# A decoder layer on one core: the router's chain cut in two steps on VectorE, and new orders of work for all engines

### What is the reference?

```python
x = x + rwkv(layernorm(x))          # mixing: key, value, receptance, a scan over the tokens
x = x + cross_attention(layernorm(x), ctx)   # 16 heads of 8 channels, 77 keys of 96 channels
x = x + experts(layernorm(x))       # 8 experts, 128 -> 512 -> 128, all computed

# in experts: the gate of each token and expert, by 25 steps of bisection in the reference
logits = xt @ Wr + br
gates = entmax_bisect(logits)       # p = max(X/2 - tau, 0)**2, tau so that sum(p) = 1
gates = where(gates > 1e-9, gates, 0)
h = relu(einsum('td,edf->etf', xt, W1) + b1)
y = einsum('etf,efd->etd', h, W2) + b2
out = einsum('etd,te->td', y, gates)
```

### Which lines change?

VectorE's step `support` ends after the sums of the support (`moments`). What followed it is a step of its own, `spread`, with its own place in VectorE's list. GpSimd's step that takes the square root gets its place under the name `spread`. The places of nearly all steps on all five engines are new. The numbers of steps and their instructions are the same otherwise.

```diff
-EXPERTS = ("router", "support", "gates", "store")
+EXPERTS = ("router", "support", "spread", "gates", "store")
...
     "gpsimd": {
...
-        "support": (46, 71, 116, 163, 207),
+        "spread": (45, 74, 118, 167, 207),
...
     "tensor": {
-        "turn0": (0, 5, 10, 22, 23, 34, 86, 381),
-        "key": (1, 11, 20, 33, 73, 272, 335, 397),
-        "warm": (2, 8, 9, 15, 16, 19, 25, 28, 29, 39, 40, 41, 49, 53, 57, 61, 70, 76, 78, 79),
-        "value": (3, 7, 12, 32, 83, 304, 358, 413),
-        "receptance": (4, 18, 21, 27, 74, 311, 350, 405),
+        "turn0": (0, 4, 10, 21, 22, 33, 85, 383),
+        "key": (1, 11, 19, 31, 74, 270, 333, 396),
+        "receptance": (2, 18, 20, 29, 75, 311, 350, 404),
+        "value": (3, 7, 12, 32, 83, 304, 360, 415),
...
+        "warm": (6, 8, 9, 14, 15, 24, 28, 30, 36, 37, 38, 40, 47, 48, 57, 66, 70, 72, 77, 78),
...
-        "scores": (30, 31, 35, 36, 45, 46, 52, 54, 92, 93, 97, 98, 107, 108, 117, 118, 180, 181, 186, 187, 193, 194,
...
+        "scores": (26, 27, 34, 35, 45, 46, 51, 53, 90, 91, 97, 98, 111, 112, 120, 121, 179, 180, 187, 188, 194, 195,
...
-        "router": (88, 170, 333, 488, 627),
+        "router": (88, 169, 334, 487, 627),
...
     "vector": {
-        "stats0": (0, 3, 4, 8, 9, 16, 18, 41),
-        "norm0": (1, 2, 6, 10, 19, 22, 25, 26, 45, 46, 49, 50, 97, 105, 180, 208),
-        "consts": (5,),
-        "maximum": (7, 31, 44, 73, 99, 209, 247, 280),
+        "stats0": (0, 4, 6, 7, 8, 16, 17, 41),
+        "norm0": (1, 2, 9, 10, 18, 22, 25, 26, 45, 46, 50, 51, 96, 97, 176, 181),
+        "consts": (3,),
+        "maximum": (5, 31, 44, 73, 98, 211, 252, 283),
...
-        "peak": (None, 56, None, 67, None, 71, None, 76, None, 113, None, 116, None, 119, None, 123, None, 159, None,
...
+        "peak": (None, 56, None, 67, None, 71, None, 75, None, 112, None, 116, None, 120, None, 124, None, 161, None,
...
-        "router": (112, 157, 239, 339, 389),
-        "support": (118, 158, 240, 342, 390),
-        "gates": (130, 174, 254, 349, 391),
+        "router": (114, 158, 241, 343, 393),
+        "support": (118, 159, 242, 345, 394),
+        "spread": (119, 160, 243, 346, 395),
+        "gates": (130, 175, 258, 355, 396),
...
             for st in orders["gpsimd"]:
-                if st[0] == "support":
+                if st[0] == "spread":
                     support(st)
...
                 link(v.tensor_tensor(inside[:, 2, 0:n, :], inside[:, 1, 0:n, :], xv, ALU.mult))
-                link(v.tensor_reduce(moments[:, :, 0:n], inside[:, :, 0:n, :], AX_X, ALU.add))
+                done(st, v.tensor_reduce(moments[:, :, 0:n], inside[:, :, 0:n, :], AX_X, ALU.add))
+
+            def spread_(st):
+
+                after(("support", st[1]))
+                n = SIZES[st[1]]
+                count, s1, s2 = moments[:, 0, 0:n], moments[:, 1, 0:n], moments[:, 2, 0:n]
+                iv, mu, sp_ = inv[:, 0:n], mean[:, 0:n], spread[:, 0:n]
                 link(v.reciprocal(iv, count))
```

More of the change, by code:

```diff
@@ L121 @@
     "sync": {
[L122 to L128, removed]
+        "replicate": (0, 3, 4, 6, 7, 17, 27, 31, 34, 41, 43, 47, 55, 65, 67, 68),
@@ L129 @@
+        "load": (1, 2, 8, 9, 11, 14, 16, 18, 20, 21, 23, 28, 32, 33, 35, 38),
+        "keys": (5, 12, 15, 22, 29, 36, 40, 48, 50, 54, 57, 61, 66, 72, 75, 79),
+        "stack": (10, 13, 19, 26, 30, 37, 45, 49, 52, 56, 58, 62, 69, 73, 76, 80),
+        "query": (None, 24, 39, 44, 51, 59, 70, 74),
+        "ask": (None, 25, 42, 46, 53, 60, 71, 78),
+        "store": (63, 64, 77, 81, 82),
     },
     "gpsimd": {
-        "stats0": (0, 1, 3, 4, 7, 8, 17, 38),
-        "exponent": (None, 2, None, None, None, 9, None, None, None, 14, None, None, None, 23, None, None, None, 31,
-            None, None, None, 98, None, None, None, 119, None, None, None, 137, None, None),
@@ L134 @@
[L134 to L138, removed]
[5 rows of a table removed]
+        "stats0": (0, 2, 3, 4, 7, 8, 16, 46),
+        "exponent": (None, 1, None, None, None, 9, None, None, None, 14, None, None, None, 22, None, None, None, 28,
+            None, None, None, 102, None, None, None, 123, None, None, None, 140, None, None),
@@ L144 @@
+        "denominator": (5, 13, 19, 29, 75, 111, 129, 147),
+        "split": (6, 10, 12, 15, 17, 18, 20, 23, 24, 26, 37, 42, 43, 51, 60, 70),
+        "stats1": (11, 21, 48, 71, 94, 125, 141, 157),
+        "stats2": (25, 27, 54, 56, 80, 89, 103, 106, 124, 139, 148, 154, 177, 187, 189, 194),
+        "hidden": (30, 31, 32, 33, 34, 35, 36, 38, 39, 40, 41, 44, 47, 49, 50, 52, 53, 55, 57, 58, 59, 61, 62, 63,
[5 rows of a table added]
             202, 203, 204, 205, 206, 208, 209, 210, 211, 212, 213, 214, 215, 216, 217, 218, 219, 220, 221, 222, 223,
@@ L168 @@
-        "hidden": (77, 78, 80, 81, 83, 84, 86, 93, 101, 102, 103, 112, 117, 120, 121, 129, 130, 133, 134, 142, 143,
[5 rows of a table removed]
+        "turn0": (0, 8, 11, 24, 30, 38, 82, 328),
+        "key": (1, 14, 22, 35, 69, 237, 292, 343),
+        "value": (2, 10, 15, 39, 80, 266, 311, 358),
+        "receptance": (3, 21, 23, 34, 71, 272, 306, 351),
+        "exp": (4, 5, 6, 9, 17, 18, 26, 27, 31, 32, 36, 37, 64, 65, 68, 70, 75, 77, 152, 153, 259, 264, 265, 268,
+            327, 331, 332, 333, 369, 374, 389, 390),
@@ new lines @@
+        "keys": (7, 16, 19, 54, 76, 111, 131, 216, 227, 278, 282, 339, 356, 407, 411, 461),
+        "split": (12, 13, 20, 29, 33, 42, 45, 52, 62, 63, 73, 98, 110, 127, 139, 161),
+        "turn1": (25, 61, 134, 194, 245, 334, 387, 427),
+        "query": (28, 66, 140, 198, 248, 341, 391, 430),
+        "scores": (40, 41, 46, 47, 50, 51, 55, 56, 87, 88, 95, 97, 108, 112, 113, 115, 170, 171, 174, 176, 179, 181,
+            184, 190, 228, 229, 239, 240, 244, 249, 250, 254, 283, 284, 291, 294, 307, 312, 317, 318, 357, 361, 366,
+            368, 376, 378, 392, 393, 418, 419, 438, 439, 449, 450, 457, 458, 467, 470, 481, 488, 495, 496, 499, 500),
@@ new lines @@
+        "turn_probs": (43, 44, 48, 49, 53, 57, 58, 59, 93, 96, 99, 100, 114, 116, 117, 120, 173, 175, 178, 180, 182,
+            185, 192, 195, 235, 238, 242, 243, 247, 252, 253, 257, 295, 296, 297, 298, 310, 314, 324, 325, 360, 371,
+            372, 375, 383, 385, 399, 400, 428, 440, 443, 444, 455, 456, 468, 469, 476, 482, 493, 494, 501, 502, 505,
+            513),
+        "turn_heads": (60, 67, 126, 130, 191, 209, 255, 267, 313, 346, 388, 405, 460, 489, 504, 517),
+        "turn2": (72, 74, 143, 146, 206, 224, 271, 281, 330, 377, 403, 410, 490, 511, 516, 523),
@@ L174 @@
+        "hidden": (78, 79, 81, 83, 84, 85, 86, 94, 105, 106, 107, 109, 118, 119, 125, 128, 129, 132, 133, 141, 142,
[5 rows of a table added]
             515, 522, 528, 529, 530, 531, 532, 533, 534, 539, 540, 541, 542, 547, 548, 549, 550, 555, 556, 557, 562,
             563, 564, 565, 566, 571, 572, 573, 574, 579, 580, 581, 582, 587),
-        "down": (87, 88, 89, 90, 108, 109, 110, 111, 122, 123, 124, 125, 137, 138, 139, 140, 147, 148, 149, 150, 157,
[5 rows of a table removed]
+        "down": (89, 90, 91, 92, 101, 102, 103, 104, 121, 122, 123, 124, 135, 136, 137, 138, 147, 148, 149, 150, 157,
[5 rows of a table added]
@@ L185 @@
     "tensor": {
-        "turn0": (0, 5, 10, 22, 23, 34, 86, 381),
-        "key": (1, 11, 20, 33, 73, 272, 335, 397),
-        "warm": (2, 8, 9, 15, 16, 19, 25, 28, 29, 39, 40, 41, 49, 53, 57, 61, 70, 76, 78, 79),
-        "value": (3, 7, 12, 32, 83, 304, 358, 413),
-        "receptance": (4, 18, 21, 27, 74, 311, 350, 405),
-        "context": (6, 13, 17, 56, 80, 113, 145, 242, 260, 319, 325, 390, 414, 474, 478, 538),
-        "mixed": (14, 42, 112, 164, 250, 373, 423, 477),
-        "turn1": (24, 65, 150, 218, 284, 387, 447, 495),
@@ L194 @@
-        "query": (26, 69, 154, 223, 288, 391, 451, 503),
-        "scores": (30, 31, 35, 36, 45, 46, 52, 54, 92, 93, 97, 98, 107, 108, 117, 118, 180, 181, 186, 187, 193, 194,
[L196 to L201, removed]
@@ L202 @@
-        "probs_v": (43, 44, 50, 51, 58, 64, 67, 68, 106, 119, 120, 121, 129, 132, 137, 139, 199, 200, 206, 209, 215,
-            219, 229, 236, 277, 286, 289, 292, 298, 301, 302, 303, 343, 352, 355, 356, 371, 386, 392, 393, 436, 437,
-            443, 446, 452, 462, 464, 465, 508, 522, 523, 524, 540, 555, 561, 567, 572, 590, 592, 593, 599, 608, 609,
-            610),
-        "turn_heads": (63, 71, 136, 144, 213, 241, 297, 306, 365, 401, 454, 469, 542, 574, 598, 613),
-        "attended": (66, 72, 141, 149, 221, 245, 300, 309, 369, 417, 456, 472, 554, 583, 601, 614),
@@ L208 @@
-        "turn2": (75, 77, 159, 166, 234, 256, 312, 323, 383, 435, 466, 481, 569, 605, 611, 619),
-        "hidden": (81, 82, 84, 85, 89, 91, 95, 99, 100, 111, 114, 116, 122, 128, 133, 138, 140, 146, 147, 151, 155,
[7 rows of a table removed]
-        "down": (87, 90, 94, 96, 103, 104, 105, 115, 124, 125, 127, 135, 142, 143, 148, 153, 156, 158, 161, 162, 169,
[7 rows of a table removed]
-        "router": (88, 170, 333, 488, 627),
```

(97 more changed lines are left out.)

### What did one profiled run look like?

The page is one execution under the profiler, slowest core; times in us unless marked ns, Lnnn a source line. Parts: engine busy times, 40 slices in busy tenths (PEclk is TensorE's granted clock), DMA queues, the critical chain, the costliest instruction groups (busy, mean ns, idle before and its releaser), DMA issues.

```text
span 354.7 us, 7103 instructions
## 1 busy us (share of the span) xinstructions
PE 330.4 (93%) x2058; PEld 287.7 (81%) x2058; DVE 261.5 (74%) x703; ACT 286.7 (81%) x653; POOL 249.4 (70%) x296
## 2 busy tenths in 40 slices
PE   2878898999869999999999999999999999999995
PEld 1656686898769999998888888888888887788785
DVE  6899999999787889789967877697435543947114
ACT  3345776998879999988988888788888886999993
POOL 2666858887884773668877758877566655899883
PEclk9999999999999999999999999999999999999999
DMA  6546258422621333153015004243021000000000
GB/s 193 122 133 161 89 135 200 110 74 63 143 50 39 96 78 101 49 94 60 3 44 120 0 2 114 66 117 107 0 54 41 0 2 0 31 2 0 1 2 30
DMA packets 32646, 24.15 MB, mean 68 GB/s; under 512 B 23136, under 2 KB 27584, under 8 KB 32608
## 3 DMA queue, kind: packets, MB, share of 16 engines
q1 hardware_dynamic: 32608, 23.70, 26.1%
HBM read 17.67 MB, written 6.01 MB: 67 GB/s over the span
## 4 chain that ended last, share of the span: by engine, by line
PE 75%; DVE 16%; issue 4%; POOL 2%; ACT 2%; DMA 1%; DVEq 0%; ACTq 0%; POOLq 0%
PE bank_z L1411 8%; PE bank_y L1439 8%; PE bank_z L1412 8%; PE bank_z L1413 8%; PE bank_y L1440 7%; PE bank_y L1441 7%; PE bank_o L1360 6%; PE bank_m L1343 4%; PE bank_m L1453 4%; PE bank_s L1334 2%; PE bank_o L1364 2%; PE bank_m L1271 2%; DVE gaps L1137 2%; DVE smax L1125 2%; PE bank_m L1272 2%
## 5 line engine op out<-in xcount | busy, mean ns | idle before, releaser
L639 POOL TENSOR_TENSOR hid_lo<-hid,hid_hi 128x512 fp32r<-128x512 f32 (+1 forms) x160 | 171.6, 1082 | 63.3 <-ACT hid L851 61.6
L847 ACT ACTIVATE hid_hi<-bank_z,pk 128x512 fp32r<-128x512 f32 (+1 forms) x160 | 96.9, 606 | 13.4 <-PE bank_z L1413 8.4
L851 ACT ACTIVATE hid<-bank_z,pk 128x512 f32<-128x512 f32 (+1 forms) x160 | 96.8, 605 | 0.7 <-POOL hid_lo L639 0.6
L1411 PE MATMUL bank_z<-x_hi,w_lo 128*128 128x512 f32 (+1 forms) x160 | 62.7, 392 | 0.3 <-ACT hid L851 0.2
L1439 PE MATMUL bank_y<-hid_hi,w_lo 128*128 128x512 f32 (+1 forms) x156 | 60.4, 387 | 0.5 <-POOL hid_lo L639 0.5
L1227 DVE SCALAR_TENSOR_TENSOR resid<-bank_m,gates,resid 128x128 f32<-128x128 f32 x126 | 36.0, 342 | 30.8 <-PE bank_m L1453 30.4
L1412 PE MATMUL bank_z<-x_lo,w_hi 128*128 128x512 f32 (+1 forms) x160 | 56.0, 350 | 0.0
L1413 PE MATMUL bank_z<-x_hi,w_hi 128*128 128x512 f32 (+1 forms) x160 | 56.0, 350 | 0.0
L1440 PE MATMUL bank_y<-hid_hi,w_hi 128*128 128x512 f32 (+1 forms) x156 | 54.4, 349 | 0.0
L1441 PE MATMUL bank_y<-hid_lo,w_hi 128*128 128x512 f32 (+1 forms) x156 | 54.3, 348 | 0.0
L1360 PEld LDWEIGHTS bank_o<-vbd,probT 128*128 128x128 f32 x256 | 33.8, 191 | 1.7 <-ACT probT L829 0.3
(11 more groups left out here) (147 smaller groups left out, 673.2 us busy)
## 6 DMA issues: line engine op xcount, KB each, us to landing
k_stack<-k_spill SPq DMA_DIRECT2D x16, 308.0 KB, 3.8
w_raw<-w SPq DMA_DIRECT2D x16, 256.0 KB, 3.1
q_stack<-q_spill SPq DMA_DIRECT2D x7, 384.0 KB, 3.7
k_stack<-k_spill SPq DMA_DIRECT2D x16, 154.0 KB, 3.8
q_spill<-q_parts SPq DMA_DIRECT2D x7, 256.0 KB, 2.2
k_spill<-k_parts SPq DMA_DIRECT2D x64, 19.2 KB, 1.9
resid<-x SPq DMA_DIRECT2D x8, 128.0 KB, 3.0
k_spill<-hid SPq DMA_DIRECT2D x3, 308.0 KB, 2.4
```

Source lines behind the costliest of these rows:

```text
L639: nc.gpsimd.tensor_tensor(hid_lo[:, i % HIDS, 0:n], hid[:, i % HS, 0:n], hid_hi[:, i % HIDS, 0:n].bitcast(F32), ALU.subtract).then_inc(hid ...
L847: nc.scalar.activation(hid_hi[:, i % HIDS, 0:n], z, ACT.Relu, bias=bias)
L851: nc.scalar.activation(hid[:, i % HS, 0:n], z, ACT.Relu, bias=bias).then_inc(hid_ready, 1)
L1411: mm(z, w1_lo[:, at], hi, start=True, stop=False)
```

### How long did it take before?

| what | value |
|---|---|
| median of 3 runs | 357.94 us |
| the profiled execution | 356.52 us |
| its span | 354.7 us |
| PE (TensorE) busy | 330.4 us, 93% |
| ACT (ScalarE) busy | 286.7 us, 81% |
| DVE (VectorE) busy | 261.5 us, 74% |
| POOL (GpSimd) busy | 249.4 us, 70% |
| chain of waits that ended last | PE 75%, DVE 16%, issue 4% |
| PE waiting for `xn_mix` of DVE | 8.5 us in 3 waits, the longest 6.1 us |
| PE waiting for `gaps` of DVE | 4.0 us in 3 waits, the longest 3.0 us |

### What did the forecast say?

The prediction took TensorE to bound the kernel after 120 us, so order matters only before that. Its sum was 357.9 - 0.7 - 0.5 = 356.7 us, with a range of 352.5 to 361 us.

### What happened to the run time?

New time over old: 0.9958, so close to no change.

The kernel took 356.09 us (median of 22 runs, 354.75 to 356.97), the kernel before 357.98 us beside it (22 runs, 355.97 to 359.85). The ratio is 0.9958, with a 95% interval of 0.9943 to 0.9972: a gain of 0.4%, some 1.5 us. The profiled execution took 356.11 us, its span is 354.3 us.

What follows compares the result with a forecast made beforehand.

Steps and rivals of the forecast that it cites:

- The step that mis-sized it: Second group's scores near 100 us: router chain stays, two more TensorE steps under the 2.98 us wait, gain 0.7 us.
- The step that had the wrong sign: Early gaps, first 20 us: constants and first maximum scan ahead of second chunk's work, 0.5 us gained, with little certainty.
- strongest way to the slower side: Kernel's start: maximum scan and constants wait in VectorE's line, second chunk's normalisation late, to 361 us; over 1% slower 0.20.
- The step on the cut: Router's chain on VectorE: cut moves little by itself; only in the fourth group one piece of other work between.
- The step on the time past 120 us: TensorE past 120 us: busy without a gap, its work only changes places, counted as nothing.

### Why was the forecast near, and which of its steps failed?

The forecast was 356.7 us with a range of 352.5 to 361, and the time was 356.09 us. The total was near by luck: a gain and a loss, each far from what was forecast for it, cancelled in part.

**The main cause of the gain is the router's chain in front of the scores on VectorE.** In the kernel before, TensorE stood still for 2.98 us at 100 us, since VectorE worked through the second group's router chain until 101.5 us and only then read the first attention scores of the third group (`gaps`, the last reader of their PSUM bank). With only the new order of the stretch from 60 to 145 us, the kernel took 353.59 us against 357.03 us, ratio 0.9906, and that wait was gone. With the old order and only the chain's second half moved behind the scores, ratio 0.9905, the wait fell to 0.30 us. The second run changes nothing else (GpSimd's root goes with it), so taking away this one wait is worth 3.4 us (2.4 to 4.4). In the traces, at a granted clock of 1.00 in both, 2.15 us of it show as less time between the second and the third group's router. The rest may be the clock: 20 of the 23 runs of the kernel before beside them have a mean clock of 0.995 or lower, and all six without the wait have 0.998 or above. That the wait brings the lower clock is not shown.

**The step that mis-sized it.** The forecast held that the succession of router, support, spread and peak is kept, so the chain stays, and that two more steps of TensorE under the wait save 0.7 us. It took the succession for the time. The chain's place in the list was the same, but in the change the router's matmuls start at 92.79 us in place of 94.24 us, and the chain from the long tensor to the last spread lasts 3.5 us in place of 6.0 us (94.27 to 97.72 against 95.48 to 101.51). It lasts 6.0 us in all three traces with the old order of this stretch and the chain whole, and 3.5 us in all four with the new one. Both ends move, and the wait of 2.98 us goes to nothing. In its place the first pair of scores waits 1.39 us for the load of the queries, which takes back a part of the gain. Why the same instructions take less time was not isolated; what GpSimd does beside them is told in the last section. The term was 0.7 us; the stretch it belongs to gave 3.4 us. The forecast also called these the second group's scores; they are the third group's, behind the second group's router.

**The step that had the wrong sign.** The constants and the maximum scan ahead of the second chunk's work were counted as a gain of 0.5 us. With only the first 60 us new the kernel took 360.21 us, against 357.03 us, ratio 1.0068: a loss of 2.4 us. In that trace GpSimd stands idle for 5.28 us before an exponent that needs the scan, with the root of the second chunk's norm behind it; VectorE itself waits 0.64 us in front of the scan in the change's trace. The forecast had named a late norm of the second chunk as its strongest way to the slower side. It does come late: its root starts 3.25 us later than with the old start, and 2.2 us of that it stands ready in GpSimd's line, behind the exponent, and not in VectorE's. How much of the 2.4 us this costs is not shown: with VectorE's and GpSimd's openings alone put back into the change, the ratio went only from 0.9958 to 0.9951, and the trace of the loss also has a stretch of 3 us at a granted clock of 0.50 behind 21 us. The Trainium skill, Perfetto Trace Analysis, section "Per-instruction lifecycle: what the profiler-reported window actually captures", says that VectorE, ScalarE and GpSimd are strictly first in, first out; the trace agrees, for the root starts only at 11.68 us behind the waiting exponent, where it starts at 8.43 us in the old order.

**What the whole change keeps of that loss.** The ratios with only the first 60 us new (1.0068), only 60 to 145 us (0.9906) and only what follows (0.9998) multiply to 0.9971, inside the interval of the whole change. With the old start put back into the change it took 354.11 us beside 356.43 us of the kernel before, ratio 0.9934, against 0.9958 for the change. That is 0.9 us, with intervals that overlap (0.9909 to 0.9958 and 0.9943 to 0.9972). Less than 2.4 us may be lost within the change; this isn't settled. With only VectorE's first 20 and GpSimd's first 3 steps put back the ratio was 0.9951, and in its trace the first router starts 0.9 us sooner while a wait of 1.2 us for the queries stays. Why the new start makes SyncE issue the load of the queries late was not tried. The lower clock may have a part in this too: 17 of the change's 22 runs have a mean clock of 0.995 or below, and none of the six with the old start put back.

**The step on the cut** was right in its outcome, that the cut moves little, and wrong in a detail: the forecast had one piece of other work between the halves in the fourth group. That piece stands between router and support. There is nothing between the halves in any group, and with the cut undone the instructions and waits are the same one by one.

**The step on the time past 120 us** was right: TensorE had hardly a gap there (227.57 us busy of the 228 from 112 us on in the trace before), and with only the lists from 145 us on new the ratio was 0.9998 (0.9981 to 1.0016).

**What the traces alone would have hidden.** The first router's matmuls start at 62.49 us in both profiled executions, so the new start looks free. But in the trace before, TensorE's slow first matmuls last until 12.57 us, and in four later traces with the same old start the router begins at 61.28 to 61.63 us. One pair of traces differs by such an amount without any change of order. Only the timed runs with joined lists showed the loss.

### What carries over to other kernels?

Where one engine bounds the kernel, look for its longest wait in the stretches where it isn't full yet, and ask what stands in front of the releaser in the releaser's own list. Here one move of five short instructions behind work that TensorE waited for was worth 3.4 us over many runs and 2.15 us in one pair of traces, more than the new order of all steps together. A step cut in two brings nothing until something is put between the halves. A change of many orders is best taken apart at places where both lists have done the same steps: the parts can have opposite signs.

### What did the runs show of the hardware?

- The same small instruction of VectorE took very different times, and each slow one ran beside a subtraction of GpSimd. The subtraction and products that make the spread of two sequences took 0.72, 0.69 and 1.19 us from 98.84 us on in the trace before, while GpSimd subtracted the low parts of the hidden tiles (98.81 to 100.28 us) and of the weights (100.23 to 101.49 us). Moved to 107.01 us, where GpSimd's last such subtraction had ended at 106.82 us and it waited for the spread, each took 0.16 us. In the change's trace the first of them took 0.69 us at 96.64 us and the next 0.16 us at 97.37 us, just after such a subtraction of GpSimd had ended at 97.31 us. That GpSimd is the cause was not isolated by a run.
- TensorE's clock fell to its lower level in the change's trace while TensorE was at work without a gap: from 99.84 to about 103.1 us, 1.2 us after it had started again from waits of 0.20 and 1.39 us. Timelines by stretch (us, busy PE, PEld, DVE, ACT, POOL, clock, DMA, GB/s):

```profile
98.00:100.00 2.00, 1.38 (x10) 1.38 (x11) 0.79 (x1) 0.49 (x3) 0.72 (x1) 0.96 0.10 9
100.00:102.00 2.00, 2.00 (x12) 2.00 (x11) 1.32 (x4) 1.54 (x5) 1.34 (x2) 0.50 0.00 0
102.00:104.00 2.00, 2.00 (x14) 2.00 (x14) 1.05 (x2) 2.00 (x7) 1.83 (x4) 0.68 0.00 0
```

  At 0.50 granted the level is 1.2 GHz, half of 2.4 GHz. Some 3.3 us at half speed cost about 1.6 us, as much as the change gains, and TensorE's busy time is 331.9 us in place of 330.4 us. The trace before had a longer wait (2.98 us) at the same place and no such fall; another kernel with the same steps at that place waited 2.97 us until 102.19 us and ran at a granted clock of 0.50 from 104 to 106 us. So the same wait is followed by the lower clock in one execution and not in another. Kernels without a wait of over 1 us there (18 runs of three kernels) have a mean clock of 0.998 or above in every run. Of the change's 22 runs, the four with a mean clock of 1.000 took 354.75 to 355.40 us and the five with 0.990 took 356.47 to 356.97 us; between these the clock doesn't order the times. The Trainium skill, TensorE: Matmul & The Clock Gate, section "Part 1: The HAM clock gate (the "warmup" mystery)", has two levels, half and full clock, for a gate that follows how busy the engine was; the trace agrees with the two levels. Why it fell in one execution and not in another no run here shows.
